# Setup of a graph kernel: the first quad's small work on VectorE, another order of waits, four idle products

**Trace summary.** How to read it: one execution, slowest core, us unless ns; L and a number is a source line. 1 busy time by engine, 2 the same in 40 slices (tenths; PEclk the granted TensorE clock), 3 DMA queues, 4 the chain that set the end, 5 groups by cost and what they waited for, 6 DMA issues and landing times.

```text
span 742.4 us, 25734 instructions
## 1 busy us (share of the span) xinstructions
PE 704.9 (95%) x10916; PEld 551.2 (74%) x10916; DVE 674.7 (91%) x811; ACT 602.2 (81%) x774; POOL 471.9 (64%) x832
## 2 busy tenths in 40 slices
PE   4599999999999999999999999999899999999995
PEld 3477777777777777777777777777777777877773
DVE  6789999989998999899989999899899999999993
ACT  4488879878888888878978888888788988888893
POOL 5846667765667766657765666776657775666712
PEclk9599999999999999999999999999999999999998
DMA  5876766876666777676686676787666687766630
GB/s 183 182 169 152 143 162 150 179 171 151 146 152 153 175 173 164 147 156 152 160 186 159 150 157 141 161 182 173 153 135 152 150 186 170 159 147 143 153 72 15
DMA packets 176306, 114.39 MB, mean 154 GB/s; under 512 B 54848, under 2 KB 165440, under 8 KB 176192
## 3 DMA queue, kind: packets, MB, share of 16 engines
q1 hardware_dynamic: 176192, 112.75, 67.2%
HBM read 81.27 MB, written 31.46 MB: 152 GB/s over the span
## 4 chain that ended last, share of the span: by engine, by line
PE 88%; DVE 4%; DMA 3%; issue 2%; ACT 1%; SPq 0%; POOL 0%; POOLq 0%
PE up L737 37%; PE msg L759 33%; PE p L718 3%; DVE z L616 3%; PE p L700 2%; PE p L788 2%; PE p L775 2%; PE p L776 2%; PE p L701 2%; PE p L707 2%; PE p L705 2%; DMA gmov<-store_ab 1%; DMA xin<-in_xw 1%; PE p L768 1%; PE p L782 1%
## 5 line engine op out<-in xcount | busy, mean ns | idle before, releaser
L616 DVE TENSOR_TENSOR z<-up,rwa 128x1024 f32<-128x1024 f32 x512 | 604.0, 1218 | 43.1 <-PE up L737 40.7
L493 ACT ACTIVATE g<-z 128x1024 f32<-128x1024 f32 x512 | 527.7, 1060 | 61.2 <-DVE z L616 56.2
L737 PE MATMUL up<-gmov,lsta 114*128 114x512 f32 x1024 | 310.1, 424 | 17.7 <-issue 9.9
L759 PE MATMUL msg<-g,wsel 128*32 128x129 f32 x8192 | 279.0, 276 | 0.2 <-ACT g L493 0.2
L737 PEld LDWEIGHTS up<-gmov,lsta 114*128 114x128 f32 x1024 | 180.4, 196 | 89.2 <-issue 68.1
L759 PEld LDWEIGHTS msg<-g,wsel 128*32 128x32 f32 x8192 | 209.7, 109 | 46.6 <-issue 23.8
L400 POOL TENSOR_TENSOR vpe<-mv,eps 128x2 f32<-128x2 f32 x32 | 6.3, 198 | 138.9 <-DVE mv L599 138.9
L474 ACT COPY ms<-msg 128x129 f32<-128x129 f32 x64 | 17.1, 267 | 53.2 <-PE msg L759 53.0
L326 POOL CAST ab_hl<-ab 128x512 fp32r<-128x512 f32 x32 | 19.5, 611 | 58.4 <-ACT ab L460 58.4
L344 POOL TENSOR_TENSOR nt<-nt,ve 128x128 f32<-128x128 f32 x93 | 42.8, 460 | 7.3
L328 POOL TENSOR_TENSOR ab_hl<-ab,ab_hl 128x512 fp32r<-128x512 f32 x32 | 41.4, 1294 | 2.6
(11 more groups left out here) (107 smaller groups left out, 693.4 us busy)
## 6 DMA issues: line engine op xcount, KB each, us to landing
gmov<-store_ab SPq DMA_DIRECT2D x64, 512.0 KB, 5.4
xin<-in_xw SPq DMA_DIRECT2D x32, 576.0 KB, 7.0
store_ab<-ab_hl SPq DMA_DIRECT2D x32, 512.0 KB, 4.0
gmov<-store_ab SPq DMA_DIRECT2D x64, 256.0 KB, 6.0
store_s<-s_hl SPq DMA_DIRECT2D x32, 256.0 KB, 2.7
lsta<-store_s SPq DMA_DIRECT2D x128, 64.0 KB
out_x<-outs SPq DMA_DIRECT2D x32, 128.0 KB, 5.1
store_r<-rT SPq DMA_DIRECT2D x32, 64.0 KB, 1.8
```

The costliest lines, as they stand in the source:

```text
L493: last = nc.scalar.activation(g[:, u % Z_RING, :, 0:D], z[:, u % Z_RING], ACT.Gelu)
L616: nc.vector.tensor_tensor(z[:, u % Z_RING], up[k.unit(u) % U_RING][:], rv.unsqueeze(2).to_broadcast([128, TILES, D]), ALU.mult).then_inc(z ...
L737: last = nc.tensor.matmul(up[n % U_RING][:, 4 * par:4 * par + 4, :].rearrange("q t f -> q (t f)"), selector[:, h], gmov[pair][0:K_ROWS, 2 ...
L759: last = nc.tensor.matmul(msg[32 * c:32 * c + 32, 0:D + 1], ws[:, at0:at0 + 32], g[:, u % Z_RING, tile, 0:D + 1], start=(u % 8 == 0 and tl ...
```

**Starting point.**

| what | value |
| --- | --- |
| time, median of 3 runs | 747.69 us (745.43 to 749.47) |
| the profiled execution | 744.66 us, span 742.4 us |
| TensorE (PE) busy | 704.9 us, 95% |
| VectorE (DVE) busy | 674.7 us, 91% |
| ScalarE (ACT) busy | 602.2 us, 81% |
| GpSimd (POOL) busy | 471.9 us, 64% |
| PE busy in 18 to 23, in 23 to 28 us | 1.96 us, 0.14 us |
| PE busy in 28 to 33, in 36 to 60 us | 4.71 of 5 us, 23.15 of 24 us |
| granted TensorE clock in 12 to 18, 18 to 33, 33 to 36, 36 to 200 us | 0.89, 0.50, 0.88, 1.00 |

**Reference program.**

```python
# x: (128, 64, 128), adj: (128, 64, 64), everything float32
def _mlp(x, W1, b1, g, beta, W2, b2):
    h = x @ W1 + b1
    mu = jnp.mean(h, axis=-1, keepdims=True)
    var = jnp.var(h, axis=-1, keepdims=True)
    h = (h - mu) * jax.lax.rsqrt(var + LN_EPS) * g + beta
    h = jax.nn.gelu(h, approximate=False)
    return h @ W2 + b2
b, n, d = slots.shape
ei = jnp.broadcast_to(slots[:, :, None, :], (b, n, n, d))
ej = jnp.broadcast_to(slots[:, None, :, :], (b, n, n, d))
edge_out = _mlp(jnp.concatenate([ei, ej], axis=-1), We1, be1, ge, bge, We2, be2)
w = adjacency * (1.0 - jnp.eye(n))
messages = jnp.einsum('bij,bijd->bid', w, edge_out)
delta = _mlp(jnp.concatenate([slots, messages], axis=-1), Wn1, bn1, gn, bgn, Wn2, bn2)
return slots + delta
```

**Change tried.** A tile `zero` of one column is filled first, and ScalarE reads it for its first gelu and for filling `wsel[1]`, which GpSimd filled before. For quad 0, the squares, the low parts and the deviations move from GpSimd to VectorE, and the variance and the Newton steps stand ahead of the loops for `gconst`; the high part is cast by ScalarE straight from PSUM. GpSimd begins its part on quad 1 only when `gconst` is done. ScalarE evicts quad 0's feature products before it copies the selectors. TensorE computes quad 0's variances ahead of quad 1's feature products, and behind the transpose of `r` waits for `r_stored` and runs four products into `msg` that nothing reads. SyncE loads quad 0's deviations and the third quad's input after one of the two selector copies instead of both. Counts of `ab_done` and `gmov_const` follow. In the drain the node output of the last but one quad stands at u = 3, behind the weighted sum, instead of at u = 1.

```diff
--- before.py
+++ after.py
@@ -139,6 +139,7 @@
         eps = sb("eps", [128, 2])
         minus_half = sb("minus_half", [128, 2])
         newton_c = sb("newton_c", [128, 3])
+        zero = sb("zero", [128, 1])
         warm = sb("warm", [128, 2])
 
         xin = sb("xin", [128, X_RING, 2, XCOLS])
@@ -195,6 +196,7 @@
         gconst_done = sem("gconst_done")
         fold_in, fold_full, fold_done = sem("fold_in"), sem("fold_full"), sem("fold_done")
         pool_const, ones_done = sem("pool_const"), sem("ones_done")
+        zero_done, wsel_zero = sem("zero_done"), sem("wsel_zero")
 
         abT_full, abT_done, sq_done = sem("abT_full"), sem("abT_done"), sem("sq_done")
         ab_full, ab_done, hi_done, lo_done = sem("ab_full"), sem("ab_done"), sem("hi_done"), sem("lo_done")
@@ -284,9 +286,10 @@
             store_rT(Quad(0))
             store_std(Quad(0))
             load_r(Quad(0))
-            sp.wait_ge(lsta_const, 2)
+            sp.wait_ge(lsta_const, 1)
             load_s(Quad(0), 0)
             load_x(Quad(2))
+            sp.wait_ge(lsta_const, 2)
             store_products(Quad(1))
 
             def iteration(k):
@@ -320,7 +323,7 @@
 
             def split(k):
 
-                pool.wait_ge(ab_done, k.count())
+                pool.wait_ge(ab_done, k.c)
                 if (k - 1).exists():
                     pool.wait_ge(ab_stored, (k - 1).count(16))
                 nc.gpsimd.tensor_copy(ab_hl[:, :, :, 0], ab[:]).then_inc(hi_done, 1)
@@ -406,23 +409,21 @@
                 nc.gpsimd.tensor_tensor(n1[:], hpre[:], rstd[:].unsqueeze(2).to_broadcast([128, 2, D]),
                                         ALU.mult).then_inc(n1_done, 1)
 
+            nc.gpsimd.memset(zero[:], 0.0).then_inc(zero_done, 1)
             nc.gpsimd.memset(wsel[0][:], 0.0).then_inc(pool_const, 1)
             nc.gpsimd.memset(eps[:], EPS).then_inc(pool_const, 1)
             nc.gpsimd.memset(minus_half[:], -0.5).then_inc(pool_const, 1)
             for n, c in enumerate(NEWTON_C):
                 nc.gpsimd.memset(newton_c[:, n:n + 1], 3 * c * c).then_inc(pool_const, 1)
             nc.gpsimd.memset(g[:, :, :, D:D + 1], 1.0).then_inc(ones_done, 1)
-            squares(Quad(0))
             pool.wait_ge(pool_const, 6)
             pool.wait_ge(const_loaded, 16)
-            split(Quad(0))
+            pool.wait_ge(gconst_done, 1)
             squares(Quad(1))
             select_weights(Quad(0))
-            deviations(Quad(0))
             split(Quad(1))
-            nc.gpsimd.memset(wsel[1][:], 0.0).then_inc(pool_const, 1)
-            pool.wait_ge(pool_const, 7)
             pool.wait_ge(w2_loaded, 16)
+            pool.wait_ge(wsel_zero, 1)
 
             def iteration(k):
                 if (k + 1).exists():
@@ -455,8 +456,7 @@
 
             def copy_ab(k, src):
                 act.wait_ge(ab_full, k.count())
-                if (k - 1).exists():
-                    act.wait_ge(lo_done, (k - 1).count())
+                act.wait_ge(lo_done, (k - 1).count())
                 nc.scalar.copy(ab[:].rearrange("q a m f -> q (a m f)"), src).then_inc(ab_done, 1)
 
             def copy_rT(k):
@@ -500,17 +500,20 @@
                 nc.scalar.copy(gmov[n][K_S:128], gconst[K_S:128].rearrange("q t f -> q (t f)").unsqueeze(1)
                                .to_broadcast([32, 4, 4 * D])).then_inc(gmov_const, 1)
 
-            act.wait_ge(pool_const, 6)
-            nc.scalar.activation(warm[:], eps[:], ACT.Gelu)
+            act.wait_ge(zero_done, 1)
+            nc.scalar.activation(warm[:, 0:1], zero[:], ACT.Gelu)
+            nc.scalar.copy(wsel[1][:].rearrange("q t s -> q (t s)"),
+                           zero[:].to_broadcast([128, UNITS * TILES * SLOT])).then_inc(wsel_zero, 1)
+            act.wait_ge(centred, 1)
+            copy_abT(Quad(0))
+            act.wait_ge(ab_full, 1)
+            nc.scalar.copy(ab_hl[:, :, :, 0], first_ab[0].rearrange("q (a m f) -> q a m f", a=2, m=2)).then_inc(hi_done, 1)
             act.wait_ge(select_loaded, 16)
             lsta_constants(0)
-            act.wait_ge(centred, 1)
-            copy_abT(Quad(0))
-            copy_ab(Quad(0), first_ab[0])
+            copy_abT(Quad(1))
+            copy_rT(Quad(0))
             lsta_constants(1)
-            copy_abT(Quad(1))
             copy_ab(Quad(1), first_ab[1])
-            copy_rT(Quad(0))
             act.wait_ge(gconst_done, 1)
             for n in range(2):
                 gmov_constants(n)
@@ -580,6 +583,28 @@
                                 in0=nt[:, 1, a].rearrange("q (jl h) -> q jl h", h=2), scalar=3 * c * c,
                                 in1=y[:, a].rearrange("q (jl h) -> q jl h", h=2), op0=ALU.add, op1=ALU.mult)
                         last.then_inc(r_done, 1)
+
+            def first_squares():
+                dve.wait_ge(abT_done, 1)
+                nc.vector.tensor_tensor(sq[:], abT[:], abT[:], ALU.mult).then_inc(sq_done, 1)
+
+            def first_low_parts():
+                dve.wait_ge(hi_done, 1)
+                nc.vector.tensor_tensor(ab_hl[:, :, :, 1], first_ab[0].rearrange("q (a m f) -> q a m f", a=2, m=2),
+                                        ab_hl[:, :, :, 0].bitcast(F32), ALU.subtract).then_inc(lo_done, 1)
+
+            def first_deviations():
+                dve.wait_ge(r_done, 1)
+                v = ve[:].rearrange("q a (jl h) -> q a jl h", h=2)
+                rv = r[:].rearrange("q jl a h -> q a jl h")
+                nc.vector.tensor_tensor(std[:].rearrange("q a (jl h) -> q a jl h", h=2), v, rv, ALU.mult).then_inc(std_done, 1)
+                for c in range(2):
+                    last = nc.vector.tensor_tensor(s_hl[:, :, c].rearrange("q a (jl h) -> q a jl h", h=2), v, rv, ALU.mult)
+                last.then_inc(s_hi_done, 1)
+                dve.wait_ge(std_done, 1)
+                dve.wait_ge(s_hi_done, 1)
+                nc.vector.tensor_tensor(s_hl[:, :, 2:4], std[:].unsqueeze(2).to_broadcast([128, 2, 2, N]),
+                                        s_hl[:, :, 0:2].bitcast(F32), ALU.subtract).then_inc(s_done, 1)
 
             def node_sum(k):
                 dve.wait_ge(h_full, k.count())
@@ -645,6 +670,12 @@
             link(nc.vector.tensor_scalar(grow[q, 0], bias[2], rowmask[q, 2, 0:1], None, ALU.mult))
             link(nc.vector.scalar_tensor_tensor(out=grow[q, 1], in0=bias[3], scalar=rowmask[q, 3, 0:1],
                                                 in1=grow[q, 0], op0=ALU.mult, op1=ALU.add))
+            first_squares()
+            first_low_parts()
+            variance(Quad(0))
+            first_guess(Quad(0))
+            first_newton()
+            first_deviations()
             for tl in range(4):
                 last = nc.vector.scalar_tensor_tensor(out=gconst[q, tl], in0=bias[0], scalar=rowmask[q, 0, tl:tl + 1],
                                                       in1=grow[q, 1], op0=ALU.mult, op1=ALU.add)
@@ -653,9 +684,6 @@
                 last = nc.vector.scalar_tensor_tensor(out=gconst[q, tl], in0=bias[1], scalar=rowmask[q, 1, tl:tl + 1],
                                                       in1=gconst[q, tl], op0=ALU.mult, op1=ALU.add)
             last.then_inc(gconst_done, 1)
-            variance(Quad(0))
-            first_guess(Quad(0))
-            first_newton()
             variance(Quad(1))
             first_guess(Quad(1))
 
@@ -792,15 +820,18 @@
             pe.wait_ge(centred, 1)
             feature_products(Quad(0))
             node_products(Quad(0), first_ab[0])
+            pe.wait_ge(const_loaded, 16)
             pe.wait_ge(abT_done, 1)
+            variances(Quad(0), first_v)
             feature_products(Quad(1))
-            pe.wait_ge(const_loaded, 16)
-            variances(Quad(0), first_v)
             node_products(Quad(1), first_ab[1])
             transpose_r(Quad(0), first_r)
+            pe.wait_ge(r_stored, 16)
+            for n in range(4):
+                nc.tensor.matmul(msg[:, 0:256], w1c[:, 0], xin[:, 0, :, XT:XT + 128], start=True, stop=True)
             pe.wait_ge(abT_done, 2)
             variances(Quad(1), p)
-            pe.wait_ge(gmov_const, 2)
+            pe.wait_ge(gmov_const, 1)
 
             def iteration(k):
 
@@ -808,9 +839,12 @@
                 for u in range(UNITS):
                     if k.exists():
                         if k.unit(u) == 1:
-                            pe.wait_ge(ab_done, 2)
+                            pe.wait_ge(ab_done, 1)
+                        if k.unit(u) == 8:
+                            pe.wait_ge(gmov_const, 2)
                         if k.unit(u) == 2:
                             pe.wait_ge(rT_done, 1)
+                            pe.wait_ge(lo_done, 1)
                         u_product(k, u)
                     if u == 1 and k.c == 0:
                         pe.wait_ge(w2_loaded, 16)
@@ -819,7 +853,7 @@
                         nc.tensor.matmul(p[:, 0:D], w2[:, WE2T:WE2T + D], wn1[:, 1], start=True, stop=True)
```

(8 more changed lines are left out.)

**Forecast.** TensorE, 95% busy in steady state, was taken as the bound, so only start and drain could move: 747.69 - 2.3 + 0.6 = 746.0 us. Likeliest 745.8 us, as the clock might come sooner; range 743.2 to 748.0 us.

**Outcome.** The kernel now needs 0.61% less time.

Over 20 executions of each kernel the changed one took 742.05 us (740.04 to 744.87) and the one before 746.94 us (743.18 to 749.99): a ratio of 0.9939, 95% interval 0.9924 to 0.9955. The two profiled executions lie close together, because each is one draw out of a scatter of some 5 to 7 us: 744.66 us with a span of 742.4 us before, 743.07 us with a span of 740.9 us after.

The account below looks back on a forecast made before the run.

Parts of the forecast that it names:

- the first quad's products are stored sooner: Start: the first quad's product store goes out at 11.0 instead of 13.32 us, its load at 14.3 us; gain 2.3 us.
- Deviations 4 us sooner, but only 2.3 us survive: Start: deviations stored near 16.5 instead of 20.3 us, but behind the product load; back near 25.5 us.
- The third quad's input near 30.3 us: Start: this load, issued behind the deviations, comes near 30.3 us; TensorE had waited for it to 32.62 us.
- The drain costs 0.6 us: Drain: the transposes of the messages wait for the moved node output, whose products and addition now follow the last sum; cost 0.6 us.
- The clock was half speed from 18 to about 33 us; a few idle products will hardly change that: Start: TensorE's half-speed clock stays nearly as it was despite the added products; no term in the sum.
- The sum: Whole kernel: 747.69 us less 2.3 us at the start plus 0.6 us in the drain, 746.0 us; likeliest 745.8 us.
- The range: Whole kernel: the time would lie between 743.2 and 748.0 us.

**Why the prediction was right in most of its steps and wrong in its sum.**

The forecast was a gain of 1.9 us, from 747.69 to 745.8 us with a range of 743.2 to 748.0 us; 742.05 against 746.94 us was measured, 4.9 us of gain. So 0.75 us of the distance to the forecast time is its starting point, the median of three executions, which over twenty came out lower; the rest is the gain. In two later groups of runs, on two chips, the changed kernel gained 3.2 us each time by the medians (ratios 0.9953 and 0.9952). The first number is at the high end, but each of them is above the forecast, by 1.3 to 3.0 us.

**The main cause: the first quad's products are stored sooner.** The forecast said that the product store leaves at 11.0 instead of 13.32 us and that everything behind it moves along. It left at 11.00 us, its load at 14.22 (before 16.54) us. Holding back this store by 3.88 us, and with it all that follows it on its queue, made the changed kernel 4.0 us slower (744.9 against 740.89 us). This step was right, and so was its size: in four profiled executions of kernels with the changed start and the four products (three of the changed kernel itself and one with the old drain) the first messages were transposed at 54.70, 53.23, 53.18 and 53.91 us, on average 53.76 us, and in two without the products at 53.21 and 53.96 us, against 55.99 us before: 2.2 to 2.4 us sooner, where 2.3 us had been forecast.

**Deviations 4 us sooner, but only 2.3 us survive: right.** Their store was issued 4.13 us earlier (16.14 instead of 20.27 us) and took 5.39 instead of 3.48 us behind the product load, so it ended at 21.53 instead of 23.75 us. The Trainium skill, in "DMA: Bandwidth & Descriptors", section "Queues, rings and completion order", says that on each DMA engine descriptors are consumed in ring order; these two durations agree with it.

**The third quad's input near 30.3 us: near it in two traces of four, sooner in the others.** It was issued at 23.10 us and landed at 30.8 us in the first trace of the changed kernel, where TensorE waited 1.49 us for it. In the two other traces of the same kernel it took 4.8 and 5.7 instead of 7.7 us, and TensorE did not wait for it. Before, TensorE had waited only 0.29 us for it.

**The drain costs 0.6 us: right.** The messages' transposes wait for the moved node output, and the drain grew from 12.25 to 12.96 us. Put back, the old drain took 12.25 us.

**"The clock was half speed from 18 to about 33 us; a few idle products will hardly change that": this is the step that failed.** The forecast put the four products at nothing in its sum, without a reason, and took only 0.2 us off its likeliest time for a clock that might come sooner. They brought the full clock at about 24 us, three microseconds after they began; in two profiled executions of the kernel without them it came at 29.8 and 31.6 us (read from the granted clock in windows). On one chip the changed kernel took 740.91 us with them and 742.34 us without, 1.5 us by the means (about 0.5 to 2.6 us). A comparison on another chip gives less: with the products and the old drain the kernel was 1.0 us faster than without the products and with the new drain, and 0.7 us of that is the drain, which leaves 0.3 us (-0.6 to 1.2). The gains over the kernel before point the same way. By the means they are 2.2 and 2.4 us in the two runs without the products, not far from the 1.7 us that start and drain add up to in the forecast, and 3.6, 3.7 and 4.5 us in the three measurements of the changed kernel. So the term that was missing is most likely this one, with some 1 us rather than nothing; its size is not settled.

How the products gain it is not shown. One would look for it at the start, but there the traces with and without them are equally early (53.76 and 53.6 us on average, above). In two of the four traces with them TensorE lost the full clock again, in one around the wait of 1.49 us for the third quad's input, in one after it had waited 1.77 us for the deviations; in the other two it kept it. The Trainium skill, in "TensorE: Matmul & The Clock Gate", section "What's actually happening", says that the throttled state is the default and that activity releases it; the rise at 24 us behind the four products agrees with that. By this rule the clock should have risen behind the products in the kernel before as well. Added there alone they did not raise it in the profiled execution (0.50 up to 32 us), and the time stayed (ratio 1.0004, 0.9989 to 1.002). And more of them are not better: with eighteen the start was the earliest of all (51.96 us) and the kernel took 745.65 us, 4.7 us more than with four, which is not explained.

**The sum.** Read from the traces, the start gives 2.2 to 2.4 us and the drain takes 0.7 us, which leaves 1.5 to 1.7 us, as forecast. Measured were 3.2 us twice and 4.9 us in the first comparison, so 1.5 to 3.4 us lie outside the start and the drain. The run with the store held back says the same: its store left 1.55 us later than in the kernel before and its drain was 0.7 us longer, and yet it was as fast (ratio 1.0005, 0.9988 to 1.0022), so about 2 us of gain (an estimate, 0.7 to 3.2 with the interval) come from something else. The four products are the candidate with a measurement behind it (0.3 and 1.5 us); what remains, above all in the first number, is open. In the traces the stretch between the first messages' transposes and the last node gelu takes 668.7 to 671.2 us in the six with the changed start and the products, 671.2 and 671.5 us in the two without the products, 671.9 us in the kernel before and 672.4 us in that kernel with the products alone. But it takes 670.2 us in a kernel before with ScalarE's order changed alone, so that a shorter steady state is not shown to belong to the change or to the products.

**The range.** It was drawn around one trace each way. The executions of one kernel scatter with a standard deviation of 0.5 to 2.0 us, and part of the scatter goes with the mean clock: over the kernel before's 29 executions of the last group the time falls by 0.7 us for each 0.001 of clock (correlation -0.69), over its 24 and 28 of the other two groups by 0.3 and 0.4 us (correlation -0.43). A profiled start shows one draw of that.

**What to carry to other kernels.**

When a setup's small steps all end in stores and loads of one queue, look first at what the first large transfer waits for; a step that becomes ready 4 us sooner behind it gives only what that transfer gives. Try a dose on that transfer (here a hold of 3.88 us, which cost 4.0 us): it tells what a microsecond there is worth, and what is left of the gain when the transfer's lead is gone belongs to something else (here about 2 us). Where the first real work follows a stretch in which TensorE has been idle, a few products that nothing reads may be worth about a microsecond or nothing, and their number and place have to be measured, and over many executions, because one trace does not show it.

**What the runs showed of the hardware that had not been expected.**

- More activity of TensorE at the start did not make more clock over the run. With eighteen products the clock was 1.00 from the start to 320 us and 0.91 in the next 20 us, where TensorE stood for 1.93 us and the clock was at 0.50 for some 3 us behind that; the median over twelve executions (0.991) was that of the kernel with four products (0.9905), and the time was 4.7 us longer.
- Four products in the same idle stretch raised the clock in one kernel and not in another: in the changed kernel they ran from 20.90 us and were at full speed by their end; in the kernel before they ran from 23.40 us, took 3.78 us, and the edge products behind them were still at 2.04 us.
- VectorE's small steps wait for GpSimd's instructions. With GpSimd's squares and selection beside them the first two Newton steps took 1.13 and 1.07 us before; with GpSimd held back 0.29 us each. In the kernel before one step of 128x3 elements (L665) took 4.16 us beside GpSimd's splitting and its fill of `wsel[1]` and ended with the fill (25.62 and 25.60 us), and 0.17 us once ScalarE did the filling. The Trainium skill, in "SBUF — State Buffer", section "SBUF: two separate sides", calls the pair of ports that VectorE and GpSimd share an exclusive lock held for the whole instruction; these durations agree with it.
- One and the same load (576 KB, the third quad's input) took between 4.8 and 7.7 us from issue to landing in executions of the same kernel.
